# An attention pipeline's operand moves: one DMA for four heads, scores issued earlier in the step, output one step after its group

### What does this kernel compute?

```python
# x: (4, 512, 512); 16 heads, 32 plain + 64 rotary dims per query/key, 32 per value
q = ln(x) @ Wqa @ Wqb                      # per head: q_nope (32), q_pe (64, rotated)
ckv = ln(x) @ Wkva                         # 128 compressed + 64 k_pe, shared by all heads
k_nope, v = split(ckv[..., :128] @ Wkvb)   # per head 32 + 32
scores = (qf @ kf.T) / sqrt(96)            # causal mask, softmax
x = x + (softmax(scores) @ v) @ Wo
x = x + id_routed_experts(ln(x))           # 4 experts, by token id
x = x + gated_experts(ln(x))               # top 2 of 8, and a shared one
```

### What was edited?

Each kind of row (rotated even, rotated odd, plain query, plain key) is moved for all four heads by one DMA, as are the negated maxima; so that one access pattern reaches all four slots, the weights and the cosine tables are laid out with the head as the fastest index on the partitions. In a step, all score tiles come ahead of the first value product, with the maxima tiles moved back by one or two places; the transposes of the maxima come after the second value product. The reciprocal is taken in four pieces of 128 columns between the maxima reductions. The output product of a group is made in the next step instead of the one after that, and the second layer norm and its scatter move up a step with it. The shared rotary key is summed in place. What is left out below are index bookkeeping and these step numbers.

```diff
+INVERT_AT = (2, 4, 6, 8)
...
         b, g = divmod(n, NG)
-        k, m, w = n + 2, n + 1, n - 2
+        k, m, w = n + 2, n + 1, n - 1
         v = [("V", b, t) for t in range(TB)] if g == 0 and n > 0 else []
         names = v[0:1] + [("E", k)] * (k < GROUPS) + v[1:3] + [("O", k)] * (k < GROUPS) + v[3:4]
         names += [("N", k), ("K", k)] * (k < GROUPS)
@@ -89,8 +90,6 @@
             names.append(("sort",))
         if w >= 0:
             names += [("Wo", w, t) for t in range(TB)]
-        if n == GROUPS - 1:
-            names += [("Wo", n - 1, t) for t in range(TB)]
...
-        QK_DONE = 16 * 4 * GROUP
-        NEG_DONE = 16 * GROUP
+        QK_DONE = 16 * 4
+        NEG_DONE = 16
 
         @block.sync
         def _(sp):
@@ -212,28 +211,29 @@
             for b in range(1, BATCH):
                 sp.dma_start(x1[:, b * TB:(b + 1) * TB, :], xv[:, b * TB:(b + 1) * TB, :]).then_inc(s_x[b], 16)
 
+            def spread(dst, src, k):
+
+                first = (k % 2) * GROUP
+                sp.dma_start(dst[:, first:first + GROUP, :], src).then_inc(s_qk[k % 2], 16)
+
             def operands(k):
 
                 sp.wait_ge(s_rope, 2 * k + 2)
-                for h in range(GROUP):
-                    slot, rows = (k % 2) * GROUP + h, slice(h * NOPE, (h + 1) * NOPE)
-                    sp.dma_start(QT[0:32, slot, :], rEO[rows, 0, :]).then_inc(s_qk[k % 2], 16)
-                    sp.dma_start(QT[32:64, slot, :], rEO[rows, 1, :]).then_inc(s_qk[k % 2], 16)
+                spread(QT[0:HALF, :, :], rEO[:, 0, :], k)
+                spread(QT[HALF:ROPE, :, :], rEO[:, 1, :], k)
                 sp.wait_ge(s_ts, pj.count["K", k])
-                for h in range(GROUP):
-                    slot, rows = (k % 2) * GROUP + h, slice(h * NOPE, (h + 1) * NOPE)
-                    sp.dma_start(QT[ROPE:QK, slot, :], nst[rows, :]).then_inc(s_qk[k % 2], 16)
-                    sp.dma_start(KT[ROPE:QK, slot, :], kst[rows, :]).then_inc(s_qk[k % 2], 16)
+                spread(QT[ROPE:QK, :, :], nst[:, :], k)
+                spread(KT[ROPE:QK, :, :], kst[:, :], k)
                 if k % NG < 2:
                     sp.wait_ge(s_kpe, k // NG + 1)
                     first = (k % 2) * GROUP
                     sp.dma_start(KT[0:ROPE, first:first + GROUP, :],
-                                 kps[:, :].unsqueeze(1).to_broadcast([ROPE, GROUP, SEQ])).then_inc(s_kp[k % 2], 16)
+                                 kps.unsqueeze(1).to_broadcast([ROPE, GROUP, SEQ])).then_inc(s_kp[k % 2], 16)
 
             def maxima(m):
                 sp.wait_ge(s_ts, pj.count["NEG", m])
-                for h in range(GROUP):
-                    sp.dma_start(QT[QROW:QROW + 1, (m % 2) * GROUP + h, :], negs[h:h + 1, :]).then_inc(s_nr, 16)
+                first = (m % 2) * GROUP
+                sp.dma_start(QT[QROW:QROW + 1, first:first + GROUP, :], negs[:, :].unsqueeze(1)).then_inc(s_nr, 16)
 
...
             def kpe_sum(b):
                 pool.wait_ge(s_tv, pj.count["kpe", b])
-                if b > 0:
-                    for p in range(2):
-                        pool.wait_ge(s_kp[p], 16 * b)
-                g.tensor_tensor(out=kps[:, :], in0=kpt[:, 0, :], in1=kpt[:, 1, :], op=ALU.add).then_inc(s_kpe, 1)
+                g.tensor_tensor(out=kps, in0=kps, in1=kpt[:, 1, :], op=ALU.add).then_inc(s_kpe, 1)
...
             def divide(n):
-                pool.wait_ge(s_ri, n + 1)
+                pool.wait_ge(s_ri, TB * n + TB)
                 pool.wait_ge(s_oc, 2 * n + 2)
...
-            def invert(n):
+            def invert(n, t):
+                tokens = slice(t * P, (t + 1) * P)
                 dve.wait_ge(s_oc, 2 * n + 2)
-                v.reciprocal(rinv[:, :], rinv[:, :]).then_inc(s_ri, 1)
+                v.reciprocal(rinv[:, tokens], rinv[:, tokens]).then_inc(s_ri, 1)
...
             do = Chain(dve, s_chain)
             for n in range(GROUPS):
                 b, gi = divmod(n, NG)
-                k, m, w = n + 2, n + 1, n - 2
+                k, m, w = n + 2, n + 1, n - 1
                 fresh_values = gi == 0 and n > 0
-                if n == GROUPS - 1:
-                    invert(n - 1)
-                if m < GROUPS:
-                    neg_max(m, 0)
                 if k < GROUPS:
                     rope_E(k)
                 if fresh_values:
                     v.tensor_copy(V[:, 1, :], tile("V", b, 1)[:, :]).then_inc(s_tv, 1)
-                if m < GROUPS:
-                    neg_max(m, 1)
-                    neg_max(m, 2)
-                if k < GROUPS:
-                    rope_O(k)
-                if fresh_values:
-                    v.tensor_copy(V[:, 3, :], tile("V", b, 3)[:, :]).then_inc(s_tv, 1)
-                if m < GROUPS:
-                    for f in range(3, NF):
+                for f in range(NF):
+                    if m < GROUPS:
                         neg_max(m, f)
-                if 0 < n < GROUPS - 1:
-                    invert(n - 1)
+                    if f == 1 and k < GROUPS:
+                        rope_O(k)
+                    if f == 1 and fresh_values:
+                        v.tensor_copy(V[:, 3, :], tile("V", b, 3)[:, :]).then_inc(s_tv, 1)
+                    if f in INVERT_AT and n > 0:
+                        invert(n - 1, INVERT_AT.index(f))
...
                 exps(n, 9)
+                exps(n, 10)
                 if m < GROUPS:
                     maxima(m)
-                exps(n, 10)
                 background(n)
...
                 scores(n, 0)
                 if fresh_values:
                     values_tile(b, 0)
-                if follow:
-                    maxima(m, 0)
                 if project:
                     query("E", k)
                 scores(n, 1)
                 if fresh_values:
                     values_tile(b, 1)
                 if follow:
-                    maxima(m, 1)
+                    maxima(m, 0)
                 scores(n, 2)
                 if fresh_values:
                     values_tile(b, 2)
                 if follow:
-                    maxima(m, 2)
+                    maxima(m, 1)
                 if project:
                     query("O", k)
                 scores(n, 3)
                 if fresh_values:
                     values_tile(b, 3)
                 if follow:
-                    maxima(m, 3)
-                    maxima(m, 4)
+                    maxima(m, 2)
                 scores(n, 4)
                 if follow:
-                    maxima(m, 5)
+                    maxima(m, 3)
                 if project:
                     query("N", k)
                 scores(n, 5)
                 if follow:
-                    maxima(m, 6)
+                    maxima(m, 4)
                 scores(n, 6)
                 if follow:
-                    maxima(m, 7)
+                    maxima(m, 5)
                 if project:
                     key(k)
                 scores(n, 7)
                 if follow:
+                    maxima(m, 6)
+                scores(n, 8)
+                if follow:
+                    maxima(m, 7)
+                scores(n, 9)
+                if follow:
                     maxima(m, 8)
-                    maxima(m, 9)
+                scores(n, 10)
                 values(n, 0)
                 if follow:
+                    maxima(m, 9)
+                sums(n, 0)
+                if follow:
                     maxima(m, 10)
-                sums(n, 0)
                 if g == 2 and b + 1 < BATCH:
                     kpe(b + 1)
-                scores(n, 8)
-                scores(n, 9)
+                values(n, 1)
+                sums(n, 1)
                 if follow:
                     shifts(m)
-                values(n, 1)
-                sums(n, 1)
-                scores(n, 10)
                 if out:
                     if w == 0:
                         pe.wait_ge(s_wl, DC)
@@ -900,9 +891,6 @@
                 if out:
                     output(w, 2)
                     output(w, 3)
-                if n == GROUPS - 1:
-                    for t in range(TB):
-                        output(n - 1, t)
...
+    def heads_last(w):
+        return w.transpose(0, 1, 3, 2)
...
-    wqb = [wqb[..., NOPE::2], wqb[..., NOPE + 1::2], wqb[..., :NOPE]]
-    wkvb = L0_attn_Wkvb.reshape(LORA, HEADS, NOPE + VD)
+    wqb = [heads_last(w) for w in (wqb[..., NOPE::2], wqb[..., NOPE + 1::2], wqb[..., :NOPE])]
+    wkvb = L0_attn_Wkvb.reshape(LORA, NG, GROUP, NOPE + VD)
...
-        "cos4": np.tile(cos * QK ** -0.5, (GROUP, 1)).astype(np.float32),
-        "sin4": np.tile(sin * QK ** -0.5, (GROUP, 1)).astype(np.float32),
+        "cos4": np.repeat(cos * QK ** -0.5, GROUP, axis=0).astype(np.float32),
+        "sin4": np.repeat(sin * QK ** -0.5, GROUP, axis=0).astype(np.float32),
```

More of the change, by code:

```diff
@@ L154, in attention_block @@
         kpt = sb("kpt", [ROPE, 2, SEQ])
-        kps = sb("kps", [ROPE, SEQ])
+        kps = kpt[:, 0, :]
```

(24 more changed lines are left out.)

### What did one profiled run look like?

One profiled execution on the slowest core, in us unless ns is written; L12 is line 12 of the kernel. 1 busy time (PEld: TensorE's weight loads), 2 busy tenths in 40 slices (PEclk: granted clock), 3 DMA queues, 4 the chain that ended last, 5 costly groups with the idle time before them and its releaser, 6 DMA issues. The chain is left out here.

```text
span 1245.1 us, 15061 instructions
## 1 busy us (share of the span) xinstructions
PE 1019.1 (82%) x4370; PEld 548.1 (44%) x4371; DVE 457.6 (37%) x869; ACT 313.4 (25%) x596; POOL 263.9 (21%) x303
## 2 busy tenths in 40 slices
PE   4688868889697896976794499956988899999994
PEld 2244434445343453533353388843433344444441
DVE  3444235454464544533355433326465200000000
ACT  1122213222132221222231333312411132332321
POOL 2501112111121111211122200015025222222222
PEclk9787889889897899988897699987999999999997
DMA  7511231122311222123312333423337545554542
GB/s 263 152 36 45 77 93 54 23 63 63 80 59 55 63 63 78 48 68 97 97 63 97 99 130 118 160 68 105 135 150 272 186 83 92 94 90 90 92 87 34
DMA packets 55805, 118.97 MB, mean 96 GB/s; under 512 B 11216, under 2 KB 11216, under 8 KB 53968
## 3 DMA queue, kind: packets, MB, share of 16 engines
q1 hardware_dynamic: 33456, 64.11, 17.9%
q0 software_dynamic: 11216, 29.76, 11.1%
q10 hardware_dynamic: 11088, 24.52, 5.6%
HBM read 47.18 MB, written 50.07 MB: 78 GB/s over the span
## 5 line engine op out<-in xcount | busy, mean ns | idle before, releaser
L448 DVE TENSOR_REDUCE negmax<-maxima 128x1 f32<-128x384 f32 (+3 forms) x176 | 110.0, 640 | 234.6 <-PE maxima L755 233.8
L596 ACT ACTIVATE PT<-scoresT 128x512 f32<-128x512 f32 (+1 forms) x176 | 98.4, 559 | 383.8 <-PE scoresT L779 380.6
L777 PE MATMUL scoresT<-QT,KT 97*128 97x128 f32 (+3 forms) x512 | 182.8, 468 | 9.0 <-DMA QT<-negs 9.0
L753 PE MATMUL maxima<-KT,QT 96*128 96x128 f32 (+3 forms) x256 | 92.4, 433 | 100.8 <-issue 63.6
L1187 PE MATMUL c_H<-w,c_xT 128*128 x312 | 143.7, 603 | 2.8 <-issue 1.5
L753 PEld LDWEIGHTS maxima<-KT,QT 96*128 96x128 f32 x256 | 50.5, 227 | 156.6 <-issue 97.2
L777 PEld LDWEIGHTS scoresT<-QT,KT 97*128 97x128 f32 x512 | 87.0, 202 | 73.3 <-issue 48.1
L1242 DVE TENSOR_TENSOR c_a<-c_H,c_sil 128x256 f32<-128x256 f32 x51 | 21.6, 423 | 226.8 <-ACT c_sil L1223 226.8
L1187 PE MATMUL c_Y<-w,c_aT 128*128 (+1 forms) x204 | 96.2, 594 | 1.7 <-ACT c_aT L1229 0.9
L1187 PEld LDWEIGHTS c_H<-w,c_xT 128*128 128x128 f32 x312 | 56.1, 189 | 66.2 <-issue 66.0
L273 POOL TENSOR_TENSOR rEO<-rot 128x512 f32<-128x512 f32 x16 | 20.3, 1269 | 304.7 <-DVE rot L432 304.7
(11 more groups left out here) (224 smaller groups left out, 1503.4 us busy)
## 6 DMA issues: line engine op xcount, KB each, us to landing
xn<-xs_c SPq DMA_DIRECT2D x39, 288.0 KB, 3.5
xs_c<-pad ACTq DMA_DIRECT2D x36, 288.0 KB, 3.3
QT<-rEO SPq DMA_DIRECT2D x128, 64.0 KB, 2.6
w<-in_w SPq DMA_DIRECT2D x8, 1024.0 KB, 5.3
xn<-xs_b SPq DMA_DIRECT2D x19, 256.0 KB, 2.6
ys_b<-xn ACTq DMA_DIRECT2D x19, 256.0 KB, 2.0
xs_b<-pad ACTq DMA_DIRECT2D x18, 256.0 KB, 3.6
w<-in_w SPq DMA_DIRECT2D x9, 512.0 KB, 3.6
```

Of the source, the lines that this page charges most:

```text
L448: v.tensor_reduce(out=negmax[:, block_, heads[0]:heads[0] + n], in_=MX[i % 2][:, 0:n * w].rearrange("p (h k) -> p h k", h=n), axis=AX.X, o ...
L596: a.activation(PT[j][:, heads[0]:heads[-1] + 1, :], ST[i % 2][:, 0:len(heads) * w].rearrange("p (h q) -> p h q", q=w), ACT.Exp).then_inc(s ...
L753: te.matmul(ps[:, x * w:(x + 1) * w], QT[0:QK, slot, block_ * P:w].bitcast(F32R), KT[0:QK, slot, 0:w].bitcast(F32R), start=(x == 0), stop= ...
L777: te.matmul(ps[:, x * w:(x + 1) * w], KT[0:QROW + 1, slot, j * P:(j + 1) * P], QT[0:QROW + 1, slot, j * P:], start=(x == 0), stop=False)
```

### What were the times without the change?

| | |
|---|---|
| profiled execution, its time | 1247.43 us |
| its span | 1245.1 us |
| PE busy | 1019.1 us (82%) |
| DVE, ACT, POOL busy | 457.6, 313.4, 263.9 us |
| QT<-rEO (L220, L221), 64 KB each | x128, 2.6 us from issue to landing |
| osb<-osb,rinv on POOL (L286) | x15, 1294 ns each |
| rinv<-rinv reciprocal on DVE (L454), 512 wide | x15, 3341 ns each |

### What was expected?

TensorE was taken to bound the attention half, interrupted by one wait per step. Waits give back 76 us and clock 26, output tiles cost about 10: a gain of about 90 us, to 1165 us, range 1135 to 1205.

### Did it help?

New time over old: 0.952, so faster.

The change takes the kernel from 1255.19 us to 1195.95 us (medians of four runs each; 1185.63 to 1199.2 after), a ratio of 0.952 with a 95% interval of 0.9447 to 0.9594. The forecast was 1165 us with a range of 1135 to 1205: the direction was right, the time lies inside the range, and two thirds of the forecast 90 us came. The profiled execution took 1199.2 us.

A forecast was written before the change was run, and what follows sets the result against it.

The forecast's parts named there:

- The wait that bounds the attention half: At each step's first maxima tile, TensorE waits for its group's rows: 98.4 us in 13 waits, about 22 to stay.
- the chain of moves, 9 to 11 us: From maxima transposes to rows landed: 9 to 11 us against about 10 us of PE work, leaving 1 to 2 us per step.
- The queue place: SyncE sends negated maxima before operands; their transposes come some 6 us after the last score tile, within 16 us of work.
- The clock term: TensorE matmuls run slow for some 5 us after each restart; 13 times 2 us, 26 us, would come back.
- The output tiles: Output tiles now wait on GpSimd's three 1.3 us operations, costing about 10 us.

### Why the forecast held within its range, with a gain a third short of it

The main cause of the gain is the merging of the moves. With only the merged moves (of the operand rows and of the negated maxima) put into the old kernel it took 1209.2 us for 1257.6 us before; with only the new order it took 1258.0 us, no gain; with both it takes 1196.0 us. Before the change, the moves of one group to its slots were 16 DMAs of 64 KB, and in every second step one more for the shared key. Issued one after another they took 11.7 us in a measured step, while TensorE had 5.2 us of work. With five issues that is 3.6 us. With the merged moves alone the waits at the first maxima tile fell from 99.9 to 69.4 us, with the whole change to 56.9 us.

Point by point:

- **The wait that bounds the attention half was named correctly.** TensorE stood still at the first maxima tile for the rows of its group and the shared key, 99.9 us in 14 waits before. After the change it is 56.9 us in 10, and with these taken out (negated maxima on ScalarE's queue) the kernel ran in 1123.2 us.
- **The term that was mis-sized: the chain of moves, 9 to 11 us.** The forecast set this chain, counted from the transposes of the maxima, against 10 us of TensorE work, and left 1 to 2 us per step, 22 us in all. In the measured step the chain took 15.4 us: 2.0 us to the first operand issue, 3.6 us of issue (3 in the forecast) and 9.9 us from the end of the last issue to the restart. The forecast gave the landing no number of its own; with the first two at 2 and 3 us its 9 to 11 us leave 4 to 6 us for it. Against the kernel before, the issue lost 8.1 us (11.7 to 3.6) and the landing gained 5.7 us (4.2 to 9.9). Small moves of 64 KB issued 0.6 us apart had landed in 2.0 to 2.6 us in the median; of the four merged ones, issued within 3 us, the last lands after 8.2 to 8.5 us in the median of every kernel with merged moves. The shared key's move, last in the six steps with 37.1 us of the 56.9, landed after 4.8 us before and 9.9 us now. With ScalarE's clears moved away the waits fell only to 46.2 us and the time by 12 us, so the longer landing is mainly the moves' own. The waits fell by 43.0 us instead of 76. The Trainium skill, DMA: Bandwidth & Descriptors, in its rules for kernel authors, says that two transfers to disjoint halves of the partitions serialize, because both use the same 16 DMA engines. That four moves to different partitions together keep all 16 engines 97% busy agrees with this; it doesn't explain that clears in flight beside them hardly delayed the last of them (8.5 us with, 8.3 us without).
- **The queue place was seen, and its cover counted a little too well.** That SyncE sends the negated maxima ahead of the operands was in the forecast. Between the last score tile and the first maxima tile TensorE had 16 us of work in the measured step, as forecast, but 8 us of it, not 6, lay ahead of the transposes, so that 8.1 us covered the chain instead of 10. When the first operand move was issued 6.1 us were left, 0.9 us more than before the change: the score tiles brought forward did not start the moves earlier in relation to the work that covers them, because the transposes of the maxima went behind the second value product. Letting the operand moves go first gave 73 us. The order alone gave nothing because what the waits for the rows lost (25.3 us) was nearly made up by the first score tile's waits for the four small moves of the negated maxima (21.2 us more), and TensorE's busy time rose by 15.0 us.
- **The clock term was too large.** 26 us were to come back because the clock would no longer fall. In the change, behind the eight waits of 4.8 to 8.8 us the four matmuls of the first maxima tile took 1.08 to 1.12 us, as they had before; behind the one of 1.6 us they took 0.66 us (the tenth wait, of 1.8 us, lies between, with 1.02 us). TensorE's busy time went from 1019.1 to 1023.6 us in the profiled pair, though the mean granted clock rose from 0.906 to 0.919 of full speed. The pair is uneven: the execution profiled before was faster than each of the four timed ones, and the one profiled after was the slowest of its four, so how much of the term failed isn't secured. The mechanism is real: over the kernels with merged moves the busy time fell together with the waits, 1030.2 us with 69.4 us of them (an execution that was the slowest of its five), 1023.6 with 56.9, 1013.8 with 46.2 and 992.7 with none, while the mean clock rose from 0.911 to 0.951. Why the kernel before, with 1019.1 us at 99.9 us of waits, stands off this row isn't shown.
- **The output tiles cost nothing.** 10 us were charged for output tiles that wait on the reciprocal, the division and the split of the group just finished. No such wait shows in the steps. Cutting the reciprocal in four costs VectorE 3.8 us per group (4 times 941 ns) instead of 3.3 us, off the path.
- **Not in the forecast: the two ends.** The first score tile waited 9.0 us for the four small moves of the negated maxima and waits 3.3 us for the single one (3.4 us with the merged moves alone). The last group's output waited 8.4 us for the split and waits 3.6 us; that comes with the new order, since it was 8.4 us with the merged moves alone and 3.6 us with the order alone. Together 10.5 us.

By the profiled pair: 43.0 us from the maxima waits (99.9 to 56.9), 10.5 us at the ends, 4.5 us lost in busy time, together 49.0 us, beside a span that fell by 47.8 us. The medians fell by 59 us; before and after spread over 10 and 14 us between runs, and the pair above leaves 11 us of the 59 without a row.

Set against the forecast: 33 us less from the waits (43.0 for 76) and 30.5 us less from the clock (4.5 lost for 26 gained), 10 us more from the stall that did not come and 10.5 us more at the ends. That makes 43 us less than the forecast 90: 47 us, as the profiled pair shows. That the time still fell inside the range is in part luck: 63.5 us were missing from two terms, and 20.5 us came from a charge that was not due and from the two ends that nobody had counted.

What stays open is why the merged moves land so late and keep the engines busy for 1.3 to 1.8 times as long per byte as the per-head ones, with rows of the same 2 KB. Being in flight together may lengthen what each packet takes, and a merged move's row order puts four rows after each other into one partition; neither was tried by itself. A shortage of bytes per second on the 16 engines it is not: with clears beside the moves they carried 245 GB/s, for 133 GB/s with the moves alone. The Trainium skill, SBUF — State Buffer, in its section on the DMA port swizzle, says that a DMA's bandwidth depends on how many of 16 ports its partitions reach, and by its formula the 32 destination partitions of one kind of row reach 8 of them. No run here varies the destination partitions, and both forms of the moves write the same ones, so that rule alone does not explain the difference.

### What carries over to other kernels?

When many small DMAs are merged, the issue time saved is only the gross gain: the landing has to be sized anew, from a trace of the merged form, since the small ones' landing doesn't carry over (2.0 us for one of 64 KB, 8.2 to 8.5 us for the last of four of 256 KB, and 9.9 us for the 512 KB of the shared key behind them). When a transfer is on the critical path, ask what stands ahead of it in its queue, and count the covering work from the instruction that releases that, not from the one that frees the buffer. Price a clock recovery wait by wait: in the change, waits cut to between 4.8 and 8.8 us still left the matmuls behind them slow, and the one cut to 1.6 us did not.

### What was not expected of the hardware?

Four moves of 256 KB between SBUF partitions, with no other large traffic, kept the 16 DMA engines 97% busy and moved 133 GB/s, while per-head moves of 64 KB with the same rows of 2 KB moved 101 GB/s at a share of 0.42. Yet with clears in flight beside the merged moves the engines moved 245 GB/s at full share, and the last of the four moves landed hardly later (8.5 us for 8.3): a DMA share near 1 didn't mean that no more bytes could pass.
